# One column of each attention turn fetched row by row by SyncE instead of by a GpSimd gather

### Which function is being tuned?

```python
def gat_layer(x, src, dst, Ws, Wd, a_s, a_d, b):   # H = 2 heads of 32
    xs = (x @ Ws).reshape(n, H, C)
    xd = (x @ Wd).reshape(n, H, C)
    al_s = jnp.einsum('nhc,hc->nh', xs, a_s)
    al_d = jnp.einsum('nhc,hc->nh', xd, a_d)
    e = leaky_relu(al_s[src] + al_d[dst], negative_slope=0.2)
    m = segment_max(e, dst, num_segments=n)
    ex = jnp.exp(e - m[dst])
    den = segment_sum(ex, dst, num_segments=n)
    alpha = ex / den[dst]
    msg = xs[src] * alpha[:, :, None]
    out = segment_sum(msg, dst, num_segments=n)
    return out.reshape(n, H * C) + b

h = relu(gat_layer(h, ...)); h = relu(gat_layer(h, ...)); h = gat_layer(h, ...)
```

### What does the change do?

`fetch_rows` reads 16 node ids from SBUF into SyncE registers and issues 16 DMAs of one table row each. A turn calls it eight times, ahead of the loads of TensorE's columns 3 to 10, to fill column 0 of slot 4 for all 128 partitions. The turn's ids are brought to one partition of `hg2` ahead of column 3, once VectorE has released slot 4 of the turn before; ahead of column 11 SyncE waits for the 128 rows and tells VectorE. GpSimd leaves that column out. `row_ids`, the ids of that column of all turns, is turned in DRAM by one more DMA at the start.

```diff
@@ -46,6 +46,7 @@
 BN_EPS, LN_EPS = 1e-5, 1e-5
 SLOPE0, SLOPE1 = 0.3, 0.2
 ONE_STEP = J * 16
+ROW_SLOT, ROW_COL, RG = 4, 0, 16
 COMPARED = (2, 1, 1, 1, 1)
 MARKED = (1, 2, 2, 2, 1)
 BY_PE = tuple(a + m for a, m in zip(COMPARED, MARKED))
@@ -88,6 +89,7 @@
         conv_dst = dram("conv_dst", (E + NPAD, C))
         gat_dst = dram("gat_dst", (E + NPAD, 2))
         msgs = dram("msgs", (CHUNKS, P, C * J))
+        row_ids = dram("row_ids", (ITER, P), i32)
         hot_ids = dram("hot_ids", (ITER * NC, P), i32)
         hot = dram("hot", (ITER * NC * 2, P, HB // 4))
         hot_m = [dram(f"hot_m{m}", (ITER, (1 << COLUMN_BITS) // 4)) for m in range(NM)]
@@ -219,6 +221,7 @@
         X4 = X[:, :].rearrange("p (h c j) -> p h c j", h=H, j=J1)
         S3 = S[:, :].rearrange("p (c j) -> p c j", j=J1)
         X3 = X[:, :].rearrange("p (c j) -> p c j", j=J1)
+        row_now = hg2[0:1, 0:2, :].rearrange("p n c -> p (n c)").bitcast(i32)
         holders = [t[:, 0:HB // 4] for t in (ein, z, z2, keep_z[:, :, :].rearrange("p c j -> p (c j)").bitcast(f32))]
         hot_in = [t.bitcast(f8).rearrange("p (i e) -> p i e", e=P) for t in holders]
         z3 = z[:, :].rearrange("p (c j) -> p c j", j=J)
@@ -267,6 +270,8 @@
         hot_loaded = [sem(f"hot_loaded{k}") for k in range(HOLDERS)]
         hot_free = [sem(f"hot_free{k}") for k in range(HOLDERS)]
         pe_taken = sem("pe_taken")
+        row_here = sem("row_here")
+        row_ids_turned, rows_landed, rows_here = sem("row_ids_turned"), sem("rows_landed"), sem("rows_here")
         blanked, marks_ready, marked, ring_used = sem("blanked"), sem("marks_ready"), sem("marked"), sem("ring_used")
         split_loaded = [sem(f"split_loaded{k}") for k in range(2)]
         split_free = [sem(f"split_free{k}") for k in range(2)]
@@ -413,6 +418,8 @@
                 sp.dma_start(ast[k], dterm_p[:, bass.ds((2 * it + k) * GN, GN), :]).then_inc(terms_loaded[k], 16)
 
             with nc.allow_non_contiguous_dma(reason="ids of whole columns, one per partition, laid in rows"):
+                sp.dma_start(row_ids.rearrange("i p -> p i"),
+                             src.rearrange("(p i b j) -> b j p i", i=ITER, b=SLOTS, j=J)[ROW_SLOT, ROW_COL]).then_inc(row_ids_turned, 16)
                 for n, (b, j) in enumerate([at for at, of in zip(PE_COLS, SOURCE) if of[0] == "compared"]):
                     sp.dma_start(hot_ids.rearrange("(i n) p -> n p i", n=NC)[n],
                                  src.rearrange("(p i b j) -> b j p i", i=ITER, b=SLOTS, j=J)[b, j]).then_inc(ids_turned, 16)
@@ -524,9 +531,28 @@
                     held(alpha_free, L * ITER + it + 1)
                     sp.dma_start(alpha_raw[:, :, :], gatd_p[:, bass.ds(it * JI, JI), :]).then_inc(alpha_loaded, 16)
 
+                def fetch_rows(it, first):
+
+                    _, nodes = nc.values_load_multi_w_load_instructions(
+                        row_now[0:1, first:first + RG], engines=(mybir.EngineType.SP,),
+                        min_val=0, max_val=N - 1, skip_runtime_bounds_check_because="ids of nodes lie in 0..N-1")
+                    for i, node in enumerate(nodes):
+                        sp.dma_start(slot_rows[first + i:first + i + 1, ROW_SLOT, ROW_COL, :],
+                                     table[bass.ds(node, 1), :]).then_inc(rows_landed, 16)
+
                 def turn(it, last):
                     for n, (way, m) in enumerate(SOURCE):
                         for h in range(2):
+                            if n == 11 and h == 0:
+                                sp.wait_ge(rows_landed, 16 * P)
+                                sp.sem_clear(rows_landed)
+                                sp.sem_inc(rows_here, 1)
+                            if n == 3 and h == 0:
+                                sp.dma_start(row_now, row_ids[bass.ds(it, 1), :]).then_inc(row_here, 16)
+                                held(slot_ready, (L + 1) * CHUNKS + it * SLOTS + ROW_SLOT + 1)
+                                held(row_here, 16 * (L * ITER + it + 1))
+                            if 3 <= n < 11 and h == 0:
+                                fetch_rows(it, (n - 3) * RG)
                             k, uses = (2 * n + h) % HOLDERS, (L * ITER + it) * ROUNDS + (2 * n + h) // HOLDERS
                             held(hot_free[k], uses + 1)
                             if way == "compared":
@@ -544,6 +570,7 @@
                 turn(ITER - 1, True)
 
             sp.wait_ge(marked, 16 * NM * ITER)
+            sp.wait_ge(row_ids_turned, 16)
             with sp.Fori(0, LAYERS) as L:
                 gat_layer(L)
 
@@ -614,7 +641,7 @@
                         pool.sem_inc(ring_used, 1)
                     pool.wait_ge(slot_ready, K0 + it * SLOTS + b + 1)
                     pool.sem_inc(pool_turn, 1)
-                    for j in range(J - by_pe[b]):
+                    for j in range(by_pe[b] > 0 and b == ROW_SLOT, J - by_pe[b]):
                         gather(slot_rows[:, b, j, :], table, ring_ids[:, b * J + j:b * J + j + 1])\
                             .then_inc(gathered[b], 16)
 
@@ -1382,7 +1409,10 @@
                             dve.drain()
                             v.tensor_tensor(here, picked[n % 3][:, 0, :], low[n], ALU.add).then_inc(pe_taken, 1)
                         dve.drain()
-                        dve.wait_ge(gat_gathered[b], (ONE_STEP - 16 * BY_PE[b]) * (L * ITER + it + 1))
+                        dve.wait_ge(gat_gathered[b], (ONE_STEP - 16 * (BY_PE[b] + (b == ROW_SLOT))) * (L * ITER + it + 1))
+                        if b == ROW_SLOT:
+                            dve.sem_inc(dve_turn, 1)
+                            dve.wait_ge(rows_here, L * ITER + it + 1)
                         v.tensor_tensor(logit0[:, :, :], slot_rows[:, b, :, C:C + 2].rearrange("p j h -> p h j"),
                                         alpha_e[:, :, 1 + b * J:1 + (b + 1) * J], ALU.add)
                         dve.drain()
```

### What did one profiled run look like?

The page is one execution under the profiler, slowest core; times in us unless marked ns, Lnnn a source line. Parts: engine busy times, 40 slices in busy tenths (PEclk is TensorE's granted clock), DMA queues, the critical chain, the costliest instruction groups (busy, mean ns, idle before and its releaser), DMA issues. The chain is left out here.

```text
span 16730.0 us, 278214 instructions
## 1 busy us (share of the span) xinstructions
PE 9710.6 (58%) x105124; PEld 9407.3 (56%) x105124; DVE 8393.1 (50%) x10877; ACT 3635.8 (22%) x3618; POOL 12506.3 (75%) x12808
## 2 busy tenths in 40 slices
PE   1000000000033698888886698888885698888884
PEld 1000000000011698888885698888885698888884
DVE  2697878888886343333333343333332333333334
ACT  0121111111186222222221121211111121111111
POOL 5777777777787777777777777777777777777776
PEclk9999999999999999999997799999997799999997
DMA  9565656565685577777774577777774577777774
GB/s 312 182 247 203 223 205 220 206 218 206 218 298 209 159 237 224 224 223 224 223 224 143 165 237 224 224 225 224 223 225 136 173 237 223 225 224 223 224 223 134
DMA packets 1000711, 3595.56 MB, mean 215 GB/s; under 512 B 290224, under 2 KB 316017, under 8 KB 999073
## 3 DMA queue, kind: packets, MB, share of 16 engines
q1 hardware_dynamic: 544272, 2829.58, 48.0%
q0 software_dynamic: 401440, 423.38, 12.8%
q10 hardware_dynamic: 54000, 326.42, 5.0%
HBM read 2349.40 MB, written 1229.02 MB: 214 GB/s over the span
## 5 line engine op out<-in xcount | busy, mean ns | idle before, releaser
L567 POOL DMA_INDIRECT rows<-table,ring_ids x11450 | 10810.6, 944 | 3519.9 <-issue 3479.0
L957 PE MATMUL banks<-T,z 128*128 128x198 bf16 x51450 | 4635.5, 250 | 229.7 <-DVE rows L1383 228.1
L957 PEld LDWEIGHTS banks<-T,z 128*128 128x128 fp8e4 x51450 | 4519.3, 98 | 266.4 <-issue 255.8
L957 PE MATMUL banks<-T,ein 128*128 128x198 bf16 x25725 | 2460.8, 257 | 955.7 <-DVE rows L1383 732.6
L957 PEld LDWEIGHTS banks<-T,ein 128*128 128x128 fp8e4 x25725 | 2345.8, 101 | 1021.5 <-issue 994.9
L924 PE MATMUL banks<-stat,ones 128*128 128x128 f32 x2 | 0.8, 501 | 4442.4 <-DVEq L1191 4442.4
L924 PEld LDWEIGHTS banks<-stat,ones 128*128 128x128 f32 x2 | 0.5, 314 | 4442.8 <-DVEq L1191 4442.8
L1386 DVE TENSOR_TENSOR logit<-rows,alpha_e 128x50 f32<-128x50 f32 x375 | 91.5, 244 | 4564.0 <-DMA rows<-table,ring_ids 4558.1
L957 PE MATMUL banks<-T,keep_z 128*128 128x198 bf16 x25725 | 2322.7, 249 | 0.0
L957 PEld LDWEIGHTS banks<-T,keep_z 128*128 128x128 fp8e4 x25725 | 2241.9, 97 | 0.0
L1154 DVE TENSOR_TENSOR T<-banks,query 128x6272 fp8e4<-128x6272 f32 x300 | 1993.3, 6686 | 41.7 <-issue 41.7
(11 more groups left out here) (260 smaller groups left out, 6768.8 us busy)
## 6 DMA issues: line engine op xcount, KB each, us to landing
z<-hot_m SPq DMA_DIRECT2D x600, 784.0 KB
z<-hot SPq DMA_DIRECT2D x450, 784.0 KB
sums<-stage_rows ACTq DMA_DIRECT2D x375, 850.0 KB
hot_m<-T SPq DMA_DIRECT2D x200, 1568.0 KB, 7.5
hot<-T SPq DMA_DIRECT2D x300, 784.0 KB, 3.4
ein<-hot_m SPq DMA_DIRECT2D x300, 784.0 KB
keep_z<-hot_m SPq DMA_DIRECT2D x300, 784.0 KB
rows<-table,ring_ids POOLq DMA_INDIRECT x11450
```

The source lines that it names most:

```text
L567: return pool.indirect_dma_start(out=out_, out_offset=None, in_=table_, in_offset=at(col))
L957: last = nc.tensor.matmul(picked[n % 3].rearrange("p t r -> p (t r)"), hot_in[k][:, i, :], T3[:, h * HALF + i, :], start=(h + i == 0), sto ...
```

### How long did it take before?

| | before |
|---|---|
| median of 3 runs | 16766.89 us (16763.99 to 16769.72) |
| the profiled execution, own time | 16731.78 us |
| its span | 16730.0 us |
| granted TensorE clock, mean | 0.948 |
| POOL busy | 12506.3 us (75%) |
| PE busy | 9710.6 us (58%) |
| DVE busy | 8393.1 us (50%) |
| DMA, mean | 215 GB/s |

### Did it help?

Run time went down by 0.54%.

| | before | after |
|---|---|---|
| median of 5 runs | 16767.83 us (16763.99 to 16769.72) | 16676.20 us (16674.48 to 16679.13) |
| ratio to before | | 0.9946, 95% interval 0.9931 to 0.996 |
| its profiled execution, own time | 16731.78 us | 16676.2 us |
| granted TensorE clock, mean | 0.948 | 0.957 |

The kernel is 91.6 us faster. The two traces differ by only 55.5 us (16730.0 to 16674.5), because the profiled execution of before was some 36 us shorter than its timed runs: a gather took 944.2 ns in it (10810.6 us over 11,450) and 946.7 ns in the trace of after (10768.7 us over 11,375), and 11,450 x 2.5 ns is 29 us. There is no trace of before at the longer time. So the medians carry the size, the traces the order of events.

What follows compares the result with a forecast made beforehand. The prediction took GpSimd's gathers to set the pace of the attention turns. From 16766.9 us it took 94 for gathers, added 11 for ids at the start and 16 for late turns: about 16700 us, between 16660 and 17350.

Steps and rivals of the forecast that it cites:

- the forecast's loop: SyncE's work between releases of slot 4 in attention turns: about 137 us, just GpSimd's new 137.4 us, so saving nearly whole.
- 75 x 1.25 = 94 us: GpSimd in the attention turns: one gather fewer in each of 75 turns saves 94 us, all on the path.
- a row: SyncE's one-row DMA with a computed address, in the fetch ahead of columns 3 to 10: estimated at 0.5 us.
- the reading of an id: SyncE reading one node id ahead of its row's DMA: estimated at 0.1 us, with no row that shows it.
- a group at 10.9 us: SyncE's 16 rows (9.6 us) with two loads: about 10.9 us, more than TensorE's 8.6 us a column.
- eight groups (87 us): SyncE's fetching ahead of columns 3 to 10, started only after VectorE releases slot 4: 8 x 10.9 = 87 us.
- TensorE's last columns (38 us): After SyncE's fetching: landing and TensorE's columns 10 to 13, about 38 us of the period.
- VectorE's last slot (12 us): VectorE's slot 4 at the end of the period: 12 us, the logits to the ids being 10.9 us.
- the direction: Whole kernel: faster by over 0.2% given 0.49, slower by over 0.2% given 0.42, within 0.2% given 0.09.
- The forecast's own way to the other side: SyncE's id and row at 0.7 us: 12.5 us a group, 150 us a turn, about 17600 us; slower given 0.42.
- turns that run late: Attention turns running late: 16 us added to the forecast time.
- the added column of ids at the start: One more column of ids turned at the kernel's start: about 11 us added, perhaps exposed.

### Why the time came out as forecast, and where the forecast's loop failed

**The main cause.** GpSimd sets the pace of the 75 attention turns, at 1.25 us a gather, and the change takes one gather from each: 75 x 1.25 = 94 us, less some 6 us for turning one more column of ids at the start, is 88 us. Measured were 91.6 us (16767.83 to 16676.20 us). This is shown and not only argued. With the gather put back and all of SyncE's new work kept, the time was that of before (16740.81 against 16733.15 us, ratio 1.0005, 0.9995 to 1.0015). With SyncE's row fetching left out and the gather left out too, the ratio to before was 0.9947 (0.993 to 0.9963), the change's own being 0.9946 (0.9931 to 0.996).

**The rows were the question, and they are hidden.** SyncE works in groups: it reads 16 ids, issues 16 rows, then the two loads of a TensorE column. The forecast put a row at 0.5 us and, with no row of a trace behind it, the reading of an id at 0.1 us, so a group at 10.9 us. Measured were 0.405 us, 0.09 us and 9.6 us. Its 0.25 us for a one-row issue was read off a load of 54 nodes into one partition; the issue of one 272-byte row took 0.23 us. The Trainium skill, "Runtime: NRT & Kernel Launch", section "Instruction fetch mechanics", puts a register load from HBM at about 200 ns. The ids of this kernel lie in SBUF and took 0.09 us each; no run here read them from HBM.

**The step that failed: the loop through SyncE, near its length by two errors of opposite sign.** The forecast closed the loop over VectorE's release of slot 4 and made it 137 us against GpSimd's 137.4: eight groups (87 us), TensorE's last columns (38 us), VectorE's last slot (12 us). Worked back from two longer kernels it is 133.0 us. Eight groups took 77 us, 10 us less, and the rest 56 us in place of 50. That rest runs another way: SyncE comes to the next turn's fetch only after TensorE has done the first column of that turn, and once that is late it waits 3.0 us for the ids to land, a step that the forecast did not have. The other 3 us are not broken down. In those two kernels SyncE issued 4 and 8 more rows, into a spare tile, in each group. They took 568 and 1354 us longer than the change, their turns were 143.4 and 153.8 us, and without the 10.4 and 20.8 us for the added rows both leave 133.0 us. In neither did SyncE wait for the release of slot 4. At the forecast's own 10.9 us a group, which is what 4 more rows make (9.6 + 1.3 us), the turn is 143.4 us and not 137, and the kernel is not faster than before but 477 us slower (17210.64 against 16733.15 us). So the direction, which the forecast itself gave hardly better odds than the opposite, came out right by luck: a row was cheaper than forecast. The forecast's own way to the other side, a row and its id at 0.7 us together and so 12.5 us a group, was priced too low at 17600 us: 8 more rows, some 12.2 us a group, took 17997.22 us.

**Idle time of SyncE was not the room.** In a stretch of 570 us in the attention turns of the changed kernel SyncE still waits 176 us, some 43 us a turn. Eight more rows a group need some 21 us a turn, less than that, and cost 18.1 us a turn. The waits lie where TensorE paces the last columns; the groups lie in series ahead of them.

**Two terms were too large.** For turns that run late the sum had 16 us; leaving SyncE's fetching out gained some 3 us at most, so this term is near zero. For the added column of ids at the start it had 11 us, a sixth of the 64.44 us that six columns took; the convolution's first load came 6.1 us later. With 94 - 6 off the median of before, 16767.83 us, the sum is 16680 us, 4 us from the measured time, where the forecast was 16700.

### What carries over to other kernels?

Find the engine whose work no other engine's wait interrupts, and price a change by what it takes from that one; large waits elsewhere can move (here over 3200 us of VectorE's, from gathers to TensorE) without any effect on the time. Before giving a side engine more work, add up the loop that passes through it, from one buffer release to the next, and compare that with the turn: here the loop had some 4 us of room in 137 us, and beyond it each us came back 75 times. A ring that lets one engine fall behind hides the lag during a stage and pays it at the stage's end.

### What did the runs show of the hardware?

- An issue of a DMA of one 272-byte row with its address in a register takes SyncE 0.23 us and one every 0.405 us; four more of the same nodes took 1.3 us together. Some issues stretched (16 rows took 6.48 to 7.88 us in one turn, a single issue up to 1.36 us); what held them up was not tried.
- A gather by GpSimd's indirect DMA, 128 rows in 1.25 us, is some 40 times cheaper a row than SyncE's single-row DMA: 128 x 0.405 = 52 us. The trade pays only because SyncE's time is off the path.
- One and the same kernel, the one before, took 16767.83 us in some executions and 16733.15 us in others, 35 us apart: more than a third of this change. A gather's mean was 947 ns in the one trace at the longer level, that of the changed kernel, and 944 ns in the others; 2.5 ns on 11,450 gathers is 29 us of the 35. That the gather was what slowed the longer executions of the kernel before is not shown, as none of them was traced. Only kernels run side by side tell such a change.
